# Placing the sixteen state-space states: eight in the attention pairs, six in feed-forward tiles, one of them in two parts

## The diff under test

Before, a group places 2 states ahead of the pairs, 7 in the pairs (none in pair 1) and 7 in the tiles 0, 1, 3, 4, 6, 7 and 8. After, it places 2 ahead of the pairs, one in each of the 8 pairs, and 6 in the tiles 0, 2, 3, 5, 7 and 8. The state of tile 0 is split on VectorE: `unit_open` (the products with B and C) comes ahead of the residual, `unit_close` (floors and scan) stays in tile 0; TensorE sends its B and C after the last pair's transposes, ahead of the projection's second half. As six instead of seven states lie in the tiles, one more decay is floored by VectorE and one fewer by ScalarE.

```diff
--- before.py
+++ after.py
@@ -26,7 +26,7 @@
 EPS = 1e-5
 
 
-UNITS = [1, 1, 1, 0, 1, 1, 1, 1, 1, 1, 0, 1, 1, 0, 1, 1, 0, 1, 1, 1, 0, 0, 0, 0]
+UNITS = [1, 1, 1, 1, 1, 1, 1, 1, 1, 1, 0, 1, 0, 1, 1, 0, 1, 0, 1, 1, 0, 0, 0, 0]
 PRE, PRE_TOO, PAIR0, LN_SLOT, TILE0 = 0, 1, 2, HP + 2, HP + 3
 TAIL_C, TAIL_LN = 9, 10
 KEYS_AT = (3, 2)
@@ -1102,6 +1102,10 @@
                 V.tensor_tensor(h[:, n % SLOTS], h[:, n % SLOTS], c, ALU.mult).then_inc(s["hc"], 1)
 
             def unit(g, n):
+                unit_open(g, n)
+                unit_close(g, n)
+
+            def unit_open(g, n):
 
                 steps.start(g * NS + n)
                 if n == 0:
@@ -1111,6 +1115,9 @@
                 steps.mark(V.tensor_tensor(v[:, :, :], u[g % 2][:, :, :], b, ALU.mult))
                 if n:
                     times_c(g, n - 1)
+
+            def unit_close(g, n):
+
                 if not act_floors(g, n):
                     dve.wait_ge(*s.at("act_da", (g * NS + n + 1) * KD))
                     d3 = da[:, n % 2].rearrange("p k (b t) -> p (k b) t", b=NB)[:, :, 1:]
@@ -1324,6 +1331,8 @@
                     for n in states(PAIR0 + p, ahead):
                         unit(g + 1, n)
                 dve.wait_ge(*s.at("out_done", g * 16))
+                for n in states(TILE0, ahead):
+                    unit_open(g + 1, n)
                 for j in range(2):
                     if j:
                         if further:
@@ -1350,7 +1359,9 @@
                     if m:
                         ffn_tile(g, m)
                     for n in states(TILE0 + m, ahead):
-                        unit(g + 1, n)
+                        if m:
+                            unit_open(g + 1, n)
+                        unit_close(g + 1, n)
                     if ahead and m == TAIL_C:
                         times_c(g + 1, NS - 1)
                     if further and m == TAIL_C:
@@ -1791,6 +1802,8 @@
                 for n in states(PAIR0 + HP - 1, ahead)[1:]:
                     send(g + 1, n)
                 weights_t(g, HP - 1)
+                for n in states(TILE0, ahead):
+                    send(g + 1, n)
                 project(g, 0, 1)
                 context(g, HP // 2 - 1, 0)
                 project(g, 1, 1)
@@ -1813,7 +1826,7 @@
                 for m, w in first:
                     half_up(g, m, w, 1)
                 for m in range(MT):
-                    now = states(TILE0 + m, ahead)
+                    now = states(TILE0 + m, ahead and m > 0)
                     if m >= 2:
                         ffn_up(g, m, 0, further)
                     if m == 1:
```

## The program it belongs to

```python
x = x + ssm(layernorm(x))
x = x + xattn(layernorm(x), ctx)
x = x + ffn(layernorm(x))

# ssm, with 16 states per channel (written through logarithms and cumulative sums)
dA = exp(max(dt * A, log(1e-38)))        # [b, t, 256, 16]
dBx = max(dt * B_ssm * xc, 1e-38)
h[t] = dA[t] * h[t - 1] + dBx[t]
y = einsum('bts,btds->btd', C_ssm, h) + D_param * xc
# xattn
scores = einsum('bhsr,bhlr->bhsl', q_r, k_r)
ctx_c = einsum('bhsl,bld->bhsd', softmax(scores), kv_r)
# ffn
y = einsum('eth,ehd->etd', silu(x @ w1) * (x @ w3), w2)
```

## Baseline

| | |
|---|---|
| time, median of 3 | 1012.19 us (1008.70 to 1012.51) |
| profiled execution | 1011.23 us, span 1009.2 us |
| TensorE matmuls (PE) busy | 851.4 us, 84% |
| VectorE (DVE) busy | 762.6 us, 76% |
| ScalarE (ACT) busy | 469.7 us, 47% |
| GpSimd (POOL) busy | 313.6 us, 31% |
| scan of a state (L1127) | 64 times, mean 2427 ns |
| mean granted TensorE clock | 0.923 of full speed |

### Its profile

One profiled execution on the slowest core, in us unless ns is written; L12 is line 12 of the kernel. 1 busy time (PEld: TensorE's weight loads), 2 busy tenths in 40 slices (PEclk: granted clock), 3 DMA queues, 4 the chain that ended last, 5 costly groups with the idle time before them and its releaser, 6 DMA issues. The chain is left out here.

```text
span 1009.2 us, 12016 instructions
## 1 busy us (share of the span) xinstructions
PE 851.4 (84%) x4156; PEld 587.9 (58%) x4156; DVE 762.6 (76%) x1005; ACT 469.7 (47%) x1177; POOL 313.6 (31%) x195
## 2 busy tenths in 40 slices
PE   0368887699997779899987879999977798999898
PEld 0154356355575558465675657665755584667786
DVE  4699998988979997888979997799578844342532
ACT  3565684355645454356725524444354422443221
POOL 4023331123221672133313661233216720000132
PEclk9669975899998899999997999999988999999899
DMA  9035951111102323311103324211032233110341
GB/s 306 5 125 219 338 213 32 64 63 43 52 1 75 98 84 136 94 64 53 43 1 100 104 72 130 92 70 57 1 99 76 82 115 113 66 45 19 100 146 52
DMA packets 43996, 92.00 MB, mean 91 GB/s; under 512 B 8032, under 2 KB 19552, under 8 KB 43328
## 3 DMA queue, kind: packets, MB, share of 16 engines
q1 hardware_dynamic: 43936, 91.23, 26.7%
HBM read 76.02 MB, written 15.20 MB: 90 GB/s over the span
## 5 line engine op out<-in xcount | busy, mean ns | idle before, releaser
L1378 PE MATMUL bank<-x_hi,w_hl 128*128 128x512 f32 x752 | 268.8, 420 | 22.5 <-DVE region L1210 11.8
L552 POOL TENSOR_TENSOR y<-y,h 128x1024 f32<-128x1024 f32 x62 | 152.5, 2460 | 188.2 <-DVE h L1127 187.6
L1378 PEld LDWEIGHTS bank<-x_hi,w_hl 128*128 128x128 f32 x752 | 145.7, 194 | 63.8 <-issue 33.4
L1127 DVE TENSOR_TENSOR_SCAN h<-da,v 128x1024 f32<-128x1024 f32 x64 | 155.3, 2427 | 5.9
L1378 PE MATMUL bank<-x_lo,w_hl 128*128 128x512 f32 x376 | 150.9, 401 | 0.0
L617 ACT ACTIVATE region<-bank 128x512 f32<-128x512 f32 x116 | 69.1, 597 | 171.6 <-PE bank L1510 113.4
L565 POOL TENSOR_TENSOR region<-region 128x512 f32<-128x512 f32 x52 | 84.8, 1632 | 177.3 <-ACT region L617 143.2
L1183 DVE TENSOR_TENSOR region<-bank,rope_q 128x1024 f32<-128x1024 f32 x96 | 115.3, 1220 | 26.0 <-PE bank L1378 23.5
L1510 PE MATMUL bank<-region,n_mat 128*64 128x512 f32 x512 | 122.7, 623 | 11.7 <-ACT region L749 8.3
L749 ACT ACTIVATE region<-bank,sm_s 128x64 f32<-128x64 f32 x256 | 76.2, 323 | 58.7 <-DVE sm_s L1195 58.7
L1636 PE MATMUL bank<-w,region 128*128 128x256 f32 x416 | 100.9, 390 | 0.0
(11 more groups left out here) (185 smaller groups left out, 1258.1 us busy)
## 6 DMA issues: line engine op xcount, KB each, us to landing
w_hl<-w_split SPq DMA_DIRECT2D x52, 512.0 KB, 3.9
w_hl<-w_split SPq DMA_DIRECT2D x32, 768.0 KB, 4.3
w<-in_w SPq DMA_DIRECT2D x52, 128.0 KB, 2.2
w_split<-w_hl SPq DMA_DIRECT2D x8, 768.0 KB, 3.3
x<-in_w SPq DMA_DIRECT2D x13, 256.0 KB, 9.3
x_raw<-in_x SPq DMA_DIRECT2D x4, 512.0 KB, 5.0
region<-in_wq SPq DMA_DIRECT2D x1, 2048.0 KB, 9.6
w_split<-x_hi SPq DMA_DIRECT2D x4, 512.0 KB, 6.0
```

Of the source, the lines that this page charges most:

```text
L552: nc.gpsimd.tensor_tensor(y[:, :, :], y[:, :, :], h[:, n % SLOTS], ALU.add).then_inc(s["y_add"], 1)
L1127: steps.link(V.tensor_tensor_scan(h[:, n % SLOTS].rearrange("p k t -> p (k t)"), da[:, n % 2].rearrange("p k t -> p (k t)"), v[:, :, :].re ...
L1378: last = mm(b, l, r, start=i_ == 0, stop=i_ == len(pairs) - 1)
```

## Expected

The prediction took VectorE to bound the kernel where the change acts, with TensorE waiting for it in both stages. A cost of 14.7 us less a gain of 19.5 us gave -4.8 us, so 1007.4 us, between 999 and 1017 us.

## On the chip

Change in run time: -0.44%.

The changed kernel takes 1008.23 us (median) against 1012.68 us for the kernel before, timed beside it: a ratio of 0.9956, 95% interval 0.9940 to 0.9973, so about 4.5 us less. The profiled executions have spans of 1005.4 us and 1009.2 us.

A forecast was written before the change was run, and what follows sets the result against it.

The forecast's parts named there:

- The state in pair 1 costs its whole price in two groups: Attention pair 1, two of three groups: already 7.04 us of convolution, no idle time, so 6.0 us each, 12 us.
- VectorE bounds the kernel in the pairs: Attention pairs: VectorE's max follows the convolution without a pause, and TensorE waits 0.34 us for the exponentials after it.
- The third group pays about 1.5 us: Attention pair 1, third group: VectorE idles 4.14 us before the max, leaving about 1.5 us of the state's cost.
- The matmuls that send B and C earlier cost 0.4 us per group: B and C products moved ahead of the projection add about 0.4 us of TensorE per group.
- The tiles give back 6.5 us per group, 19.5 us: Feed-forward stages: 7.8 us per group off VectorE's list, counted as 6.5 us because TensorE begins to limit some tiles.
- The sum: Whole kernel: cost 14.7 us less gain 19.5 us gives -4.8 us, so 1007.4 us.
- The named way to a slower kernel: Lightened feed-forward tiles: TensorE limits sooner, each stage gives back only 3 us against 14.7 us cost; about 1018 us.

## Looking back

### Why the prediction was right on the whole, and where its terms were off

The prediction was 1007.4 us, 4.8 us below the kernel before; measured are 1008.23 us and a ratio of 0.9956, 4.5 us. The outcome called likeliest, faster by over 0.5% (chance 0.47), did not quite come: it is 0.44%, with an interval on both sides of 0.5%. **Main cause of the outcome:** the feed-forward tiles became 16.1 us shorter over three groups (-6.5, -3.6, -6.0) because VectorE's list there lost one state and the opening products of another, and the attention pairs became 11.9 us longer (+5.7, +5.6, +0.6) because the moved state landed in a pair where VectorE's list was already nearly full in two groups. The two parts of the change carry this unequally: the split of tile 0's state alone measured a ratio of 0.9944 (0.9920 to 0.9967), the new places alone 0.9983 (0.9958 to 1.0009), which is no difference that can be told. So the clear gain is the split's, and by the stages of one execution the moved state about pays for itself: 10.9 us in the pairs against 11.6 us in the tiles when only the places were changed. The sum of the two timed parts, 7.4 us, is more than the 4.5 us of the whole, within what the intervals allow.

- **The state in pair 1 costs its whole price in two groups (predicted 6.0 us each).** Measured 5.2 us in pairs 1 and 2 (24.0 to 29.2 us, in both groups), also when only the places were changed, and the cause was the one named: with the convolution of that pair cut down in both kernels, the state's cost fell to 1.2 us. But the composition was not foreseen. The state took 5.95 us; the six convolution steps beside it shrank from 7.04 to 4.92 us, which took 2.1 us off. TensorE, after a pause of 3.40 us where it had paused 0.34 us, ran its next sixteen matmuls in 5.35 us instead of 3.65 us, and VectorE then waited 1.42 us for TensorE ahead of the max after that, so pair 2 became 1.4 us longer. The prediction had neither effect, and they partly cancelled: 5.95 - 2.1 + 1.4 is 5.2 us.
- **"VectorE bounds the kernel in the pairs", and pair 1 has no idle time.** Too strong. In the kernel before TensorE waited only 0.34 us for the exponentials behind VectorE's max, and VectorE itself paused 1.27 us for TensorE in that pair:

```profile
430.05 2.53 DVE L1183 TENSOR_TENSOR region<-bank,rope_q 128x1024 f32<-128x1024 f32 x2 [1.27 <-PE bank L1378]
```

With 2.9 us of the convolution taken off VectorE the kernel before was only 0.4 us shorter in pairs 1 and 2 (23.6 against 24.0 us), and VectorE waited for TensorE ahead of each max. The two engines were nearly level: what was added to VectorE showed almost in full, what was taken from it hardly. No run added work to TensorE there or took it away.
- **The third group pays about 1.5 us.** The difference of the two figures it goes by, 6.0 - 4.14, is 1.9 us. The whole stage of the pairs paid 0.6 us, pairs 1 and 2 of it 0.35 us: 4.14 us of idle time took up most of the state, and in pair 2 a wait of VectorE of 0.96 us for the query's products is gone.
- **The matmuls that send B and C earlier cost 0.4 us per group.** With the split alone the pairs took 0.3 to 0.4 us more, of which 0.25 us in the last pair, where these matmuls stand.
- **The tiles give back 6.5 us per group, 19.5 us.** This is the term that was mis-sized: 16.1 us, or 5.4 us per group. The state that left the tiles gave 3.7, 3.5 and 4.4 us when only the places were changed (its length is 5.55 us), the opening products 0.8, 2.1 and 1.7 us with the split alone (their length is 2.3 us). The reason for a discount was named, TensorE beginning to limit the tiles, and taken too small: VectorE's waits for a tile, by way of ScalarE from TensorE, grew from 16.4 to 25.7 us over the three stages. The second group gave only 3.6 us, the others 6.5 and 6.0 us. A scan of 4.29 us (most take 2.29 us) is no reason for that, as the kernel before has one of 4.28 us in the same stage. In the changed kernel with the convolution cut, whose tiles are the same program, the second group took 73.9 us, where the changed kernel had 75.5 us, so about 1.6 us of it is scatter rather than a property of the group.
- **The sum.** By the stages the costs were 12.9 us with the middle stage (predicted 14.7 us), the gain 16.1 us (predicted 19.5 us), and about 0.6 us came from elsewhere in the span. Both terms were overestimated, and the two misses partly cancelled, so that the total came this near is in part luck.
- **The named way to a slower kernel,** tiles that TensorE limits and that give back only 3 us each, came in part: TensorE limits more of the tiles than before, but they gave back 5.4 us each on average, as TensorE still waits for VectorE in the same tiles (23.3 us over the three stages, 35.4 us before).

What stays open: whether the new places add to the split's gain or take from it. By the stages of one execution each, the split alone gains 3.3 us, the places alone lose 0.6 us and the whole change gains 3.2 us; by the times it is 5.7, 1.7 and 4.5 us of gain, with intervals that overlap.

### What to carry to other kernels

Price a moved step at its new place by what that engine's list already holds there: the same 6 us state cost 5.2 us beside a convolution and 0.35 us in the same pair of a group without one. Here a step cut in two, whose first half fitted a wait (2.3 us into 2.48 us), gained time that could be told, and one moved whole from one busy list to another did not. When an engine looks full, take work away on trial before calling it the bound: two engines may be level.

### What the runs showed of the hardware

VectorE's convolution steps, which read two tensors from SBUF, were held by GpSimd products that also read and write there. Of the six steps in the kernel before, four last 0.70 to 0.75 us and two are longer. In VectorE's timeline:

```profile
434.72 1.42 DVE L1014 SCALAR_TENSOR_TENSOR u<-conv_in,conv_w,u 128x512 f32<-128x512 f32 x1
436.06 2.85 DVE L1014 SCALAR_TENSOR_TENSOR u<-conv_in,conv_w,u 128x512 f32<-128x512 f32 x1
```

The first stands beside GpSimd's product for the softmax weights (434.14 us, 1.44 us long), the second beside its add (435.55 us, 2.81 us long). Six steps took 7.04 us with the add beside them, 4.92 us with it moved ahead, where the step beside the weights still took 1.41 us, and 7.03 us with the add put back. Even a step on one of 64 positions was held for 2.40 us. The Trainium skill states this rule on its page "SBUF — State Buffer", section "Who interferes with whom": a VectorE instruction with two SBUF inputs contends with a GpSimd instruction that reads SBUF; its section "SBUF: two separate sides" adds that whichever of the two starts first keeps the shared ports for its whole instruction, while the other is blocked fully. The traces agree: one step beside the add carries its delay (2.85 us against 0.75 us), one beside the weights' product another (1.42 us), and the other four next to none.

TensorE's granted clock was 1.00 in the pair's sixteen matmuls of the kernel before, which followed a pause of 0.34 us; in the changed kernel it was 0.68 over the same matmuls after a pause of 3.40 us, so part of that stretch ran at the lower of the two levels, 1.2 instead of 2.4 GHz:

```profile
444.50:448.20 3.70, 3.68 (x17) 1.15 (x17) 3.70 (x5) 1.66 (x3) 1.91 (x1) 1.00 0.46 179
```

```profile
448.15:453.55 5.40, 5.36 (x17) 1.54 (x17) 5.40 (x7) 1.68 (x3) 1.91 (x1) 0.68 0.00 0
```

These are the stretches of the kernel before and of the changed one; the columns are the stretch in us, its length, busy us and instructions of PE, PEld, DVE, ACT and POOL, the granted clock, the share of the DMA engines and GB/s. Here a pause that another engine caused was paid a second time: 3.06 us more of waiting was followed by 1.7 us of slower matmuls. The other kernels' traces bear this out. In the changed kernel with the convolution cut the pause was 0.40 us and the sixteen matmuls took 3.65 us; in the kernel before, in pair 0, they took 5.16 us at a granted clock of 0.70 after a pause of 2.86 us; with GpSimd's add put back they took 5.00 us after a pause of 5.31 us, so the loss did not grow with the pause.
